# Sixteen slots of a fused GCN and masked-attention kernel dealt out anew

**Profile.** The page is one execution under the profiler, slowest core; times in us unless marked ns, Lnnn a source line. Parts: engine busy times, 40 slices in busy tenths (PEclk is TensorE's granted clock), DMA queues, the critical chain, the costliest instruction groups (busy, mean ns, idle before and its releaser), DMA issues.

```text
span 954.3 us, 15520 instructions
## 1 busy us (share of the span) xinstructions
PE 873.3 (92%) x4656; PEld 539.9 (57%) x4656; DVE 785.0 (82%) x2384; ACT 754.7 (79%) x1875; POOL 139.4 (15%) x115
## 2 busy tenths in 40 slices
PE   4667999999999999999999999999999999989792
PEld 4555656565565656565565656556565656545341
DVE  7566777889898988889898888989888898877855
ACT  4145888888888888888888888888888888899970
POOL 6201010112111110212111111211211021111111
PEclk8788999999999999999999999999999999999997
DMA  4287455462645655263555636164565626264001
GB/s 143 50 109 97 67 79 78 66 80 61 86 80 68 101 78 91 53 85 64 79 90 79 100 58 86 55 87 86 68 100 74 83 58 86 48 89 67 2 24 44
DMA packets 48866, 71.51 MB, mean 75 GB/s; under 512 B 5008, under 2 KB 23440, under 8 KB 48784
## 3 DMA queue, kind: packets, MB, share of 16 engines
q1 hardware_dynamic: 48784, 70.54, 48.0%
HBM read 11.27 MB, written 8.39 MB: 21 GB/s over the span
## 4 chain that ended last, share of the span: by engine, by line
PE 73%; DVE 13%; DMA 4%; ACT 4%; issue 4%; POOL 1%; SPq 1%; DVEq 0%; POOLq 0%
PE ps L313 24%; PE ps L480 11%; PE ps L464 10%; PE ps L467 10%; PE ps L444 10%; PE ps L339 8%; DVE neg_s L772 4%; DVE y L815 2%; ACT neg_s L593 2%; DVE stats L779 2%; DMA k_stack<-stage_lo 1%; DVE yt_lo L719 1%; ACT pt L585 1%; DMA q_stack<-c_rows 1%; DMA beta<-in_L_gnn_ln_beta 1%
## 5 line engine op out<-in xcount | busy, mean ns | idle before, releaser
L593 ACT ACTIVATE neg_s<-neg_s,neg_max 128x512 f32<-128x512 f32 x512 | 368.7, 722 | 66.3 <-DVE neg_max L772 64.8
L772 DVE CUSTOM_DVE_ANT_0 neg_s<-ps,negmask 128x512 f32<-128x512 f32 x512 | 332.5, 686 | 64.0 <-PE ps L444 34.9
L585 ACT ACTIVATE pt<-ps 128x512 f32<-128x512 f32 x512 | 274.1, 590 | 16.9 <-PE ps L467 16.7
L467 PE MATMUL ps<-q_stack,k_stack 98*128 98x512 f32 x512 | 268.9, 583 | 3.3 <-DMA q_stack<-c_rows 3.1
L464 PE MATMUL ps<-negmask_t,ident_b 128*128 128x512 bf16 x512 | 199.4, 389 | 7.2 <-ACT pt L585 7.2
L444 PE MATMUL ps<-k_stack,q_stack 96*128 96x512 f32 x512 | 173.1, 413 | 8.8 <-DVE neg_max L772 5.9
L480 PE MATMUL ps<-pt,v 128*32 128x512 f32 x1024 | 136.2, 604 | 0.0
L444 PEld LDWEIGHTS ps<-k_stack,q_stack 96*128 96x128 f32 x512 | 98.3, 193 | 45.0 <-DVE neg_max L772 17.2
L464 PEld LDWEIGHTS ps<-negmask_t,ident_b 128*128 128x128 bf16 x512 | 49.4, 96 | 118.6 <-issue 86.1
L467 PEld LDWEIGHTS ps<-q_stack,k_stack 98*128 98x128 f32 x512 | 102.6, 200 | 4.4 <-DMA q_stack<-c_rows 3.9
L931 POOL TENSOR_TENSOR xb<-x_raw,bias_g 128x512 f32<-128x512 f32 x31 | 39.9, 1288 | 438.0 <-DMA x_raw<-in_x 438.0
(11 more groups left out here) (94 smaller groups left out, 1401.1 us busy)
## 6 DMA issues: line engine op xcount, KB each, us to landing
q_stack<-stage_hi SPq DMA_DIRECT2D x64, 256.0 KB, 5.9
k_stack<-stage_hi SPq DMA_DIRECT2D x64, 256.0 KB, 8.2
q_stack<-stage_lo SPq DMA_DIRECT2D x32, 256.0 KB, 5.6
k_stack<-stage_lo SPq DMA_DIRECT2D x32, 256.0 KB, 9.8
out<-o SPq DMA_DIRECT2D x16, 512.0 KB, 3.2
x_raw<-in_x SPq DMA_DIRECT2D x31, 256.0 KB, 3.4
pt<-in_adj SPq DMA_DIRECT2D x2, 512.0 KB, 4.1
q_stack<-c_rows SPq DMA_DIRECT2D x64, 8.0 KB, 1.9
```

Source lines behind the costliest of these rows:

```text
L467: nc.tensor.matmul(ps[:, bank, :], k_stack[parity(b)][0:KC, h, m * P:(m + 1) * P], q_stack[parity(b)][0:KC, h, :], start=False, stop=True) ...
L585: nc.scalar.activation(pt[:, u % PT_RING, n, :], ps[:, st_bank(u, n)[0], :], ACT.Exp).then_inc(p_exp, 1)
L593: nc.scalar.activation(neg_s[:, k % MS_RING, :], neg_s[:, k % MS_RING, :], ACT.Exp, bias=neg_max[:, parity(b), col], scale=-1.0, accum_out ...
L772: nc.vector.tensor_tensor_reduce(out=neg_s[:, k % MS_RING, :], in0=ps[:, SA + (k if k < 4 else k + 1 if k < 20 else k + 2) % 2, :], in1=ne ...
```

**Old kernel.**

| | before |
|---|---|
| time, median of 3 | 958.35 us (953.47 to 958.81) |
| profiled execution | 956.08 us, span 954.3 us |
| TensorE (PE) busy | 873.3 us, 92% |
| VectorE (DVE) busy | 785.0 us, 82% |
| ScalarE (ACT) busy | 754.7 us, 79% |
| GpSimd (POOL) busy | 139.4 us, 15% |
| transfers of the queue | 70.54 MB, 48.0% of 16 engines |
| PE, DVE, ACT busy in 400 to 454 us | 52.70, 47.24, 45.84 of 54 us |
| the same in 60 to 80 us | 12.78, 16.66, 10.71 of 20 us |

**Reference program.**

```python
B, N, D, H, F = 16, 512, 256, 8, 32            # f32 everywhere; adj is 512 x 512, about 2% nonzero, shared
deg = adj.sum(axis=1)
norm_adj = adj * rsqrt(deg)[:, None] * rsqrt(deg)[None, :]
y = layernorm(x + norm_adj @ (x @ w_gcn) + b_gcn)              # x: (16, 512, 256)
q, k, v = split(y @ w_qkv)                                     # 8 heads of 32
attn = softmax(where(adj == 0, -inf, q @ k.T * 32 ** -0.5))    # (16, 8, 512, 512)
o = (attn @ v) @ w_proj + b_proj
out = layernorm(y + o + layernorm(o) * gamma + beta)
```

**Change tried.** All work stays; its slots, the banks of the GCN and the order of some waits and loads change. In a step without `filling`, TensorE's other work stood in slots 0 (values), 1 and 4 (projection), 3 (transposes), 5, 6, 11, 12 (queries and keys), 7 to 10 (aggregation), 13, 14 (GCN), 15 (values). Now it stands in 0, 1 (values), 2, 3 (projection), 4 (transposes), 6, 7, 12, 15 (queries and keys), 8 to 11 (aggregation), 13, 14 (GCN). In the filling step the GCN moves from slots 11, 12 to 13, 14, and the values from 13, 14 to the first slots of step 0. The copies, remainders, additions and statistics of the other engines move along, and SyncE loads the second half of the keys at the head of the next step.

```diff
                     sp.dma_start(out_v[index(b)], o[:, :, :]).then_inc(stored, 16)
 
             def step(i):
+                if i != 0:
+                    load_stack(i, 1, 1)
                 if not first_step(i):
                     load_x(minus(i, -2), 0)
                 if i == 0:
                     load_stack(0, 1, 0)
-                    load_stack(0, 1, 1)
                 load_c(minus(i, 1), 1)
                 if not first_step(i):
                     load_x(minus(i, -2), 1)
+                if i == 0:
+                    load_stack(0, 1, 1)
                 load_stack(minus(i, -1), 0, 0)
                 load_stack(minus(i, -1), 0, 1)
                 load_c(i, 0)
                 if not filling(i):
                     load_stack(minus(i, -1), 1, 0)
-                    load_stack(minus(i, -1), 1, 1)
                 store(minus(i, 2))
 
             run(sp, step)
...
                 if live(b):
                     if b == 1:
                         pe.wait_ge(qk_lo_set, upto(2 * G, 0, 2 * G))
-                    if c == 1:
-                        wait(pe, v_set, upto(2, minus(b, 1), 2))
-                        pe.wait_ge(y_set, upto(T, b, T))
-                    else:
-                        wait(pe, o_set, upto(2, minus(b, 3), 1))
+                    wait(pe, v_set, upto(2, minus(b, 1), c + 1))
+                    wait(pe, o_set, upto(2, minus(b, 3), c + 1))
+                    pe.wait_ge(y_set, upto(T, b, T))
                     for t in range(T):
                         last = nc.tensor.transpose(ps[:, misc_bank(c), t * P:(t + 1) * P],
...
                     elif g:
                         pe.wait_ge(qk_lo_set, upto(2 * G, b, which + 1))
                         pe.wait_ge(z_lo_set, clipped(C, minus(b, -1), which + 1))
-                    elif which:
-                        wait(pe, o_set, upto(2, minus(b, 3), 2))
+                        if which:
+                            pe.wait_ge(r_set, clipped(2, minus(b, -1), 1))
                     cols = slice(which * D + g * P, which * D + (g + 1) * P)
                     split_sum(ps[:, misc_bank(2 * g + which), :],
                               [((wq_hi[:, c, cols], wq_lo[:, c, cols]), (yt_hi[:, c, :], yt_lo[:, c, :]))
...
                 if live(b):
-                    if h == 0:
-                        wait(pe, o_set, upto(2, minus(b, 1), 1))
-                        pe.wait_ge(v_set, clipped(2, minus(b, -2), 1))
-                    else:
-                        wait(pe, o_set, upto(2, minus(b, 1), 2))
-                        pe.wait_ge(v_set, clipped(2, minus(b, -2), 2))
-                        pe.wait_ge(yt_lo_set, clipped(C, minus(b, -3), 1))
+                    wait(pe, o_set, upto(2, minus(b, 1), h + 1))
+                    pe.wait_ge(v_set, clipped(2, minus(b, -2), h + 1))
                     if h == 0:
                         pe.wait_ge(ot_lo_set, upto(G, b, G))
                     for n in range(2):
...
@@ -490,34 +485,25 @@
                     if s % 2 == 1:
                         n = (s - 15) % 16 // 2
                         weigh(i if s == 15 else minus(i, 1), n // T, n % T)
-                    if s == 0 and i != 0:
-                        values(i, 1)
-                    if s in (0, 1) and i == 0:
-                        queries_keys(0, 1, s)
-                    if s in (1, 4):
-                        project(back, s // 4)
-                    if s == 3:
+                    if s in (0, 1):
+                        values(i, s)
+                    if s in (2, 3):
+                        if i == 0:
+                            queries_keys(0, 1, s - 2)
+                        project(back, s - 2)
+                    if s == 4:
+                        transpose_y(front, 0)
                         transpose_y(front, 1)
-                        transpose_y(front, 0)
-                    if s in (5, 6):
-                        queries_keys(front, 0, s - 5)
-                    if 7 <= s < 11:
-                        c, half = ((s - 7) % 2, (s - 7) // 2) if first_step(i) else ((s - 7) // 2, (s - 7) % 2)
+                    if s in (6, 7):
+                        queries_keys(front, 0, s - 6)
+                    if 8 <= s < 12:
+                        c, half = ((s - 8) % 2, (s - 8) // 2) if first_step(i) else ((s - 8) // 2, (s - 8) % 2)
                         aggregate(first, c, half)
-                    if filling(i):
-                        if s in (11, 12):
-                            gcn(first, 2 * s - 22)
-                            gcn(first, 2 * s - 21)
-                        if s in (13, 14):
-                            values(front, s - 13)
-                    else:
-                        if s in (11, 12):
-                            queries_keys(front, 1, s - 11)
-                        if s in (13, 14):
-                            gcn(first, 2 * s - 26)
-                            gcn(first, 2 * s - 25)
-                        if s == 15:
-                            values(front, 0)
+                    if s in (12, 15) and not filling(i):
+                        queries_keys(front, 1, s // 15)
+                    if s in (13, 14):
+                        gcn(first, 2 * s - 26)
+                        gcn(first, 2 * s - 25)
                     if s == 1:
                         transpose_c(minus(i, 1), 1)
                     if s == 9:
...
@@ -615,27 +601,29 @@
                 for s in range(SLOTS):
                     exp_row(i if s else last, (2 * s - 2) % TILES)
 
-                    if s in (0, 1) and i != 0:
-                        v_copy(i, s)
-                    if s in (14, 15) and filling(i):
-                        v_copy(front, s - 14)
-                    if s == 4:
+                    if s == 0 and i != 0:
+                        qk_hi(i, 1, 1)
+                    if s in (1, 2):
+                        v_copy(i, s - 1)
+                    if s in (3, 4) and i == 0:
+                        qk_hi(0, 1, s - 3)
+                    if s == 5:
+                        yt_hi_part(front, 0)
                         yt_hi_part(front, 1)
-                        yt_hi_part(front, 0)
-                    if s in (6, 7) or s in (12, 13) and not filling(i):
-                        qk_hi(front, s // 12, s % 6)
-                    if s in (1, 2) and i == 0:
-                        qk_hi(0, 1, s - 1)
+                    if s in (7, 8):
+                        qk_hi(front, 0, s - 7)
+                    if s == 13 and not filling(i):
+                        qk_hi(front, 1, 0)
                     if s in (6, 14):
                         ot_round(last, (s - 6) // 8)
                     exp_row(i if s else last, (2 * s - 1) % TILES)
-                    if s in (9, 11):
-                        z_hi_part(first, (s - 9) // 2)
+                    if s in (10, 12):
+                        z_hi_part(first, (s - 10) // 2)
                     if s == 1:
                         inverse_root(front, 0)
-                    if s == 6:
+                    if s == 7:
                         inverse_root(back, 1)
-                    if s == 14:
+                    if s == 12:
                         inverse_root(back, 2)
                     exp_t(*unit_of_slot(i, s))
                     if s == 0:
...
@@ -856,17 +844,21 @@
             def step(i):
                 first, front, last, back = minus(i, -2), minus(i, -1), minus(i, 1), minus(i, 2)
                 for s in range(SLOTS):
-                    if s in (2, 5):
-                        o_add(back, s // 5)
-                    if s in ((12, 13) if filling(i) else (14, 15)):
-                        r_add(first, s % 2)
-                    if s == 4:
+                    if s == 0 and i != 0:
+                        qk_lo(i, 1, 1)
+                    if s in (3, 4) and i == 0:
+                        qk_lo(0, 1, s - 3)
+                    if s in (3, 4):
+                        o_add(back, s - 3)
+                    if s == 5:
+                        yt_lo_part(front, 0)
                         yt_lo_part(front, 1)
-                        yt_lo_part(front, 0)
-                    if s in (6, 7) or s in (12, 13) and not filling(i):
-                        qk_lo(front, s // 12, s % 6)
-                    if s in (1, 2) and i == 0:
-                        qk_lo(0, 1, s - 1)
+                    if s in (7, 8):
+                        qk_lo(front, 0, s - 7)
+                    if s == 13 and not filling(i):
+                        qk_lo(front, 1, 0)
+                    if s in (14, 15):
+                        r_add(first, s - 14)
                     if s == 1:
                         c_column(last, 1)
                     if s == 9:
@@ -879,21 +871,21 @@
                         ot_lo_part(last, (s - 6) // 8)
                     mask_and_max(i, 2 * s)
                     mask_and_max(i, 2 * s + 1)
-                    if s in (9, 11):
```

(33 more changed lines are left out.)

**After the run.** Change in run time: +10.1%.

| | before | after |
|---|---|---|
| time, median of 6 | 957.95 us | 1052.82 us |
| profiled execution, its span | 956.08 us, 954.3 us | 1051.78 us, 1050.0 us |
| PE, DVE, ACT busy | 873.3, 785.0, 754.7 us | 910.8, 793.1, 766.0 us |
| PE idle (span less busy) | 81.0 us | 139.2 us |
| mean granted clock | 0.973 | 0.931 |

The kernel is slower by a factor of 1.1011, 95% interval 1.0988 to 1.1034. (One disturbed execution of 2129.88 us is left out.) TensorE does the same work, yet idles 58.2 us more and is busy 37.5 us more. (The trace of after lacks 76 of TensorE's 4656 records, so its busy time is, if anything, a little higher than shown.)

A forecast was written before the change was run, and what follows sets the result against it. TensorE was taken to bound the kernel, busy 52.7 of every 54 us. About 27 us net over 13 steps and 3 us in the filling were added to the old time; predicted 986 us, range 965 to 1008 us.

The forecast's parts named there:

- the loss of each of the 13 steps that load x: Settled steps: VectorE's later split of x delays mask and score; net 1.5 to 3 us each, about 27 us.
- 958 + 27 + 3: Kernel before, plus about 27 us for the 13 steps that load x, plus 3 us in the filling.
- the load of x behind the second key stack on one queue: Head of a step: a 768 KB stack goes ahead of x, landing near 441 us, x near 442.6 us.
- The lateness of x: VectorE's split of x, at 438.06 us before, was to come some 4.5 us later.
- a score in slot 3: Score at 441.62 us, waiting for its maximum, follows the mask at 440.65 us, which starts about 3 us later.
- What the new slots give back: TensorE's waits for y and yt_lo, together 1.25 us a batch; most removed, some 16 us in all.
- the second transpose: It also waits for the projection's addition, which VectorE reaches late, so the 1.25 us gain is largely eaten there.
- The filling: First values now come after the first scores, costing 3 us.
- The other side: x overtakes the stack or VectorE catches up unnoticed: only 16 us come off, about 943 us; faster by over 1%: 0.09.

The follow-up runs named there:

- The late case of the old slots: The kernel before, with only the second key stack's load moved to the head of the next step, ahead of x; all slots as before: 1030.38 us, ratio 1.0784.

**Why the prediction had the right side and the wrong size.**

The forecast was 986 us, slower than 958, with an upper bound of 1008; the kernel took 1052.82 us. The step that failed is the loss of each of the 13 steps that load x: it was put at 1.5 to 3 us net and measured 6.6. The stop of TensorE in it was sized too small, and the lower clock behind the stop was put at nothing. (The forecast's own terms, 958 + 27 + 3, add up to 988 us and not 986; that changes nothing.)

**The main cause of the measured outcome is the load of x behind the second key stack on one queue, and it was named.** With x put back ahead of the keys, and every slot as changed, the kernel took 968.36 us, 13.1 us above the old kernel's time beside it in place of 94.9. With that order alone in the old kernel it took 1030.38 us against 955.25. VectorE needs x in slot 1. Against the old kernel x came 6.8 us after its issue instead of 3.4 us, and was issued 1.7 us later in the step (2.03 us behind the first mask in place of 0.34). With the new slots and x first, x also took 6.1 us to land, but it was issued 9.1 us earlier in the step, because it no longer stood behind SyncE's wait for the keys' remainder. So the order does its harm in two ways, by the bytes ahead of x and by the wait ahead of its issue.

**The lateness of x was forecast well, its effect on TensorE too small.** The forecast had the split start 4.5 us later. Measured from the first mask of the step, it starts 8.90 us after it (423.80 less 414.90) instead of 4.36 us (438.06 less 433.70): 4.54 us later. Some of this is luck: the 5.9 us taken for each part of the keys' stack is the median of the queries' parts, where the page of before has 8.2 and 9.8 us for the keys'; in this step the three parts took 4.2, 5.6 and 6.8 us. From there 3 us were passed on to a score in slot 3: 1.5 us were taken off for the projection's addition, which leaves that slot, though this addition takes only 0.69 us in the kernel before (439.41 us there), and 0.46 us came back, as the first part of the split took 1.38 us instead of 0.92. In fact TensorE stopped one tile earlier, at the second score tile of slot 2, which waits until VectorE has copied the row of offsets out of its bank; that copy stands right behind the split and had no slack. The copy starts 4.41 us later (10.72 us behind the first mask instead of 6.31), and the stop is 4.23 us in place of 3.

**The term that was missing is the clock.** TensorE was taken to go on at the pace it had. After the 4.23 us stop the records show a granted clock of 0.50, the level of 1.2 GHz, from about 423.8 to 430.7 us, of which TensorE works the last 4.8 us. With 18 extra matmuls laid into each stop the clock stayed at 1.00 and the kernel took 1026.31 us, 26.5 us less than without them. That is 2 us a step for the clock; standing still costs the other 56 to 58 us, some 4.4 us a step. "TensorE: Matmul & The Clock Gate" of the Trainium skill tells, under "HAM oscillation — how this bites in real kernels", of the same pattern: a wait for a transfer in each tile sends TensorE back to the low clock, and the price is paid each time. The windows of this case agree, with 0.50 after the stop in one kernel and 1.00 where it was filled.

**What the new slots give back was rightly held to be eaten, but elsewhere.** TensorE's two waits of before, for y and for the remainder of its transposes, together 1.25 us a step, did go. The forecast had the second transpose eat the gain; no such wait shows. VectorE does 1.7 us of additions in each of slots 8 and 9, and TensorE waits for it in slots 9 and 10, 1.5 us a step. With x in time and the second additions moved from slot 9 to 10, the wait in slot 10 (0.8 us a step) was gone and a step fell from 54.78 to 53.79 us; the wait in slot 9, for a maximum, stayed (11.0 us in 14 times), and its cause is open. The kernel took 955.66 us, the same as before.

**A step then reads:** 4.2 us for the stop, some 2 to 2.5 us for the clock, 1.5 us for slots 9 and 10, less 1.25 us for the waits that went: 6.5 to 7.0 us, where 61.14 less 54.56 gives 6.58. The forecast said 1.5 to 3 us.

**The filling was forecast at 3 us.** In the kernel with x put back ahead of the keys the stretch up to batch 2 is 5.1 us longer than before, and the one behind batch 14 is 4.9 us longer, which was not forecast. In the filling TensorE waits there 3.7 us for the keys' stack instead of 0.8, and 4.9 us for the offsets instead of 3.1; this is read from the traces and no run parts it. Behind batch 14 the mean clock is 0.93 instead of 0.96 and TensorE is busy 158.3 us instead of 151.3; what makes the end longer was not tried.

**The other side** was that x overtakes the stack or that VectorE catches up unnoticed, at 943 us. Neither happened: in the late step x arrived 6.8 us after its issue, and 4.2 us of VectorE's delay of 4.5 us reached TensorE. "DMA: Bandwidth & Descriptors" of the Trainium skill says, under "Queues, rings and completion order", that each DMA engine takes descriptors in the order of its ring. The 6.8 us here, against a median of 3.4 us before, agree with that.

**What to carry to other kernels.**

Moving a piece of work to a later slot also moves its transfer, and on a shared queue that transfer may then stand ahead of one that is needed sooner: list the issues in their new order, and put the one with the nearest deadline first. A transfer whose source is not ready holds back the issue of all behind it as well, here by 9 us for x. Two lines of order were worth 82 to 85 us of 1053. A stop like this one, 4.2 us on a busy TensorE, must be priced with the lower clock behind it, here about half as much again as the stop itself. And when a wait goes from a full engine's slot, look whether the engine that fed it has only moved its crowd to another slot.

**What the hardware showed unexpectedly.**

VectorE's first split of x takes 0.92 us in the old kernel, 1.38 us in the changed one, and 0.35 us for most other tiles of the same shape. What differs is how much longer GpSimd's running addition still lasts when the split begins. The old kernel (its split starts at 438.06 us), the changed kernel, the kernel with x put back ahead of the keys, and a split with no GpSimd work beside it:

```profile
437.53 1.30 POOL L931 TENSOR_TENSOR xb<-x_raw,bias_g 128x512 f32<-128x512 f32 x1 [20.14 <-DMA x_raw<-in_x]
438.06 0.92 DVE L692 TENSOR_SCALAR x_hi<-x_raw,d_inv 128x256 fp32r<-128x256 f32 x1
```

```profile
423.77 1.26 POOL L923 TENSOR_TENSOR xb<-x_raw,bias_g 128x512 f32<-128x512 f32 x1 [28.54 <-DMA x_raw<-in_x]
423.80 1.38 DVE L680 TENSOR_SCALAR x_hi<-x_raw,d_inv 128x256 fp32r<-128x256 f32 x1 [4.46 <-DMA x_raw<-in_x]
```

```profile
451.86 1.29 POOL L931 TENSOR_TENSOR yb<-yb,o 128x512 f32<-128x512 f32 x1 [10.48 <-DVE o L703]
452.92 0.39 DVE L680 TENSOR_SCALAR x_hi<-x_raw,d_inv 128x256 fp32r<-128x256 f32 x1
```

```profile
432.52 0.35 DVE L680 TENSOR_SCALAR x_hi<-x_raw,d_inv 128x256 fp32r<-128x256 f32 x1
```

The addition still had 0.77, 1.23 and 0.23 us to run, and each split ended about 0.15 us after it, as if it made headway only then. The late case of the old slots (468.04 us, 1.38 us) fits too. VectorE's masks, which read PSUM, take 0.69 us with or without GpSimd beside them. The rows agree that GpSimd's addition holds the split up; no run takes the addition away. The other surprise is how well extra work pays: 18 matmuls a step, used by nobody, made the changed kernel 26.5 us faster.
